# A fused two-layer graph kernel: another stage between the layers

**Trace summary.** One profiled execution on the slowest core, in us unless ns is written; L12 is line 12 of the kernel. 1 busy time (PEld: TensorE's weight loads), 2 busy tenths in 40 slices (PEclk: granted clock), 3 DMA queues, 4 the chain that ended last, 5 costly groups with the idle time before them and its releaser, 6 DMA issues.

```text
span 1786.2 us, 38950 instructions
## 1 busy us (share of the span) xinstructions
PE 1449.4 (81%) x13334; PEld 624.9 (35%) x13334; DVE 1580.5 (88%) x1609; ACT 1499.9 (84%) x1543; POOL 897.1 (50%) x667
## 2 busy tenths in 40 slices
PE   5888888888888888888888888888888343999886
PEld 3222222222222222222222222222222233989886
DVE  4999999999999999999999999999998286667666
ACT  2999999999999999999999999999999143766775
POOL 4666666666666666666666666666665011000000
PEclk8899999999999999999999999999999676999998
DMA  4111111121111111111111111111110203878664
GB/s 161 48 48 47 47 47 47 51 68 49 47 47 47 47 47 62 58 48 47 47 47 47 57 60 50 47 47 47 47 48 24 59 0 112 294 253 277 230 245 141
DMA packets 45067, 144.73 MB, mean 81 GB/s; under 512 B 5017, under 2 KB 10009, under 8 KB 44953
## 3 DMA queue, kind: packets, MB, share of 16 engines
q1 hardware_dynamic: 44952, 143.89, 24.3%
q10 hardware_dynamic: 64, 0.13, 0.0%
HBM read 141.31 MB, written 2.69 MB: 81 GB/s over the span
## 4 chain that ended last, share of the span: by engine, by line
DVE 38%; PE 33%; issue 22%; DVEq 2%; ACT 2%; DMA 1%; SPq 0%; ACTq 0%; POOL 0%; POOLq 0%
DVE big L841 33%; PE ps L564 11%; PE ps L454 11%; PE ps L461 5%; PE ps L475 5%; DVEq L839 2%; ACT big L697 1%; DVE stat L994 1%; DVE big L1072 1%; ACT big L718 0%; DVE big L1092 0%; DVE big L1004 0%; DVEq L841 0%; PE ps L434 0%; PE ps L426 0%
## 5 line engine op out<-in xcount | busy, mean ns | idle before, releaser
L841 DVE SCALAR_TENSOR_TENSOR big<-ps,low_d,fifth 128x1024 f32<-128x1024 f32 x1024 | 1232.5, 1276 | 33.5 <-PE ps L461 32.1
L618 ACT ACTIVATE big<-big,w_exp 128x1024 f32<-128x1024 f32 x1024 | 1152.0, 1144 | 79.3 <-DVE big L841 54.2
L475 PE MATMUL ps<-big,h_tile 128*32 128x256 f32 x8192 | 631.6, 392 | 3.0 <-ACT big L618 3.0
L461 PE MATMUL ps<-q_rows,pick_sb 24*128 24x512 bf16 x2048 | 399.3, 387 | 169.4 <-DVE big L841 169.4
L360 POOL TENSOR_TENSOR fifth<-fifth,adj_in 128x1024 f32<-128x1024 f32 x130 | 331.0, 2566 | 388.7 <-DVE fifth L762 388.7
L461 PEld LDWEIGHTS ps<-q_rows,pick_sb 24*128 24x128 bf16 x2048 | 96.2, 91 | 644.2 <-DVE big L841 559.4
L475 PEld LDWEIGHTS ps<-big,h_tile 128*32 128x32 f32 x8192 | 176.3, 108 | 230.9 <-issue 192.2
L367 POOL TENSOR_TENSOR rest<-rest 128x1024 bf16<-128x1024 f32 x130 | 246.8, 1898 | 10.2
L564 PE MATMUL ps<-fifth,big 128*128 (+1 forms) x2048 | 238.2, 280 | 14.3 <-DVE big L1072 14.2
L365 POOL TENSOR_TENSOR rest<-adj_in 128x1024 f32<-128x1024 f32 x130 | 245.9, 1892 | 0.0
L564 PEld LDWEIGHTS ps<-fifth,big 128*128 128x128 f32 x2048 | 236.8, 197 | 16.4 <-issue 15.3
(11 more groups left out here) (112 smaller groups left out, 336.6 us busy)
## 6 DMA issues: line engine op xcount, KB each, us to landing
adj_in<-adjT SPq DMA_DIRECT2D x130, 512.0 KB, 3.8
agg<-adjT SPq DMA_DIRECT2D x128, 512.0 KB, 4.5
big<-xT SPq DMA_DIRECT2D x4, 512.0 KB, 5.9
out<-big SPq DMA_DIRECT2D x8, 256.0 KB, 4.7
big<-pick SPq DMA_DIRECT2D x1, 512.0 KB, 7.3
q_rows<-part_dram SPq DMA_DIRECT2D x2, 192.0 KB
rows_sb<-rows SPq DMA_DIRECT2D x1, 256.0 KB, 8.1
part_dram<-big SPq DMA_DIRECT2D x4, 48.0 KB
```

Source lines behind the costliest of these rows:

```text
L461: last = nc.tensor.matmul(z_ps[:, q, b, :], pick_sb[b * HP:b * HP + QT, h, :], q_rows[b * HP:b * HP + QT, ib * IB + b * HALF:ib * IB + (b ...
L475: last = nc.tensor.matmul(acc[c * HP:(c + 1) * HP, g, b, half * QUART:(half + 1) * QUART], h_tile[:, q, g * HG + c, :], weights[:, q, g * ...
L618: nc.scalar.activation(weights[:, q, h, :], weights[:, q, h, :], ACT.Exp, scale=w_exp[:, h:h + 1]).then_inc(weight_ready, 1)
L841: nc.vector.scalar_tensor_tensor(out=weights[:, q, h, :], in0=z_ps[:, q, :, :].rearrange("p b n -> p (b n)"), scalar=low_d[:, bass.ds((jt ...
```

**Starting point.**

- median of 3 runs: 1783.41 us (1781.85 to 1786.85)
- profiled execution: 1788.0 us, span 1786.2 us
- busy share: PE, DVE, ACT, POOL: 81%, 88%, 84%, 50%
- 120 to 1300 us: DVE, POOL busy: 1151.02, 766.13 of 1180.00 us
- 1400 to 1420 us: DVE, ACT busy, PE clock: 5.97, 0.03 of 20.00 us, 0.50
- 1460 to 1480 us: DVE, ACT, PE busy, PE clock: 17.88, 7.75, 10.48 of 20.00 us, 0.83

**Task.**

```python
def layer0(x, adj, W, a_src, a_dst, edge_W, edge_b, fuse_W, fuse_b, g, b):   # N=4096, F=128, H=8, D=16
    h = (x @ W.T).reshape(N, H, D)
    s = einsum('nhd,hd->nh', h, a_src)[:, None] + einsum('nhd,hd->nh', h, a_dst)[None]
    s = s + adj[:, :, None] * edge_W[:, 0] + edge_b
    s = where(adj[:, :, None] > 0, s, -inf)
    s = softmax(where(s >= 0, s, 0.2 * s), axis=1)
    y = einsum('ijh,jhd->ihd', s, h).reshape(N, 128) @ fuse_W.T + fuse_b
    return relu(layernorm(y) * g + b)

def layer1(x, adj, H_v):
    logits = where(adj != 0, adj * (x @ H_v)[None], lowest)
    return softmax_over_edges(logits) @ x

x = layernorm(x + layer0(x, adj, ...))
out = layernorm(x + layer1(x, adj, H_v))
```

**Change tried.** The x rows are loaded into the adjacency buffers as layer 0 leaves them. For blocks 0 to 2, z goes to DRAM, back, is inverted, and the inverses are broadcast to all rows of a head (`z_wide`) while the next block runs; GpSimd multiplies the block's sums by them. The last block's z does the same inside the middle stage, with its inversion ahead of chunk 2 on DVE and on POOL (`INVERT = 2`). The last gather stands ahead of all projections (`FIRST = 0`). The projection's weights are centred in the prologue and stand twice side by side, plain for the variance and times `ln_g` for the output; so no mean is subtracted from y, and the squares are taken from PSUM. The bias goes in with the weights. Each chunk's projection has two PSUM banks, two sets in turn. Both cross-partition maxima go by a matmul with the identity and a reduction on DVE instead of a GpSimd operation. Layer 1's zero fills stand one block earlier. Redoing the middle on out-of-range data (`m = 1`) is a second copy that this input doesn't enter.

```diff
+FIRST = 0
+INVERT = 2
+CHECK = 5
...
-        x_all = big[:, 2 * N:3 * N]
+        x_all = adj_in[:, :, :].rearrange("p r n -> p (r n)")
...
-            with sp.Fori(1, STEPS // AHEAD) as kk:
+            def adj_tiles(kk):
+
                 for r in range(AHEAD):
                     sp.wait_ge(neg_ready, kk * AHEAD + r + 1)
                     sp.wait_ge(adj_mm, kk * AHEAD + r + 1)
                     sp.dma_start(adj_in[:, r, :], adjT[bass.ds(kk * (AHEAD * P) + r * P, P), :]).then_inc(adj_arrived[r], 16)
...
+            def z_leave(ib):
+
+                for g in range(NG):
+                    sp.wait_ge(agg_ready[g], ib * NH + NH)
+                    sp.dma_start(z_rows[g * HG:(g + 1) * HG, bass.ds(ib * IB, IB)], agg[D:P:HP, g, bass.ds(ib * IB, IB)]).then_inc(z_out, 16)
+
+            def z_back(ib):
+
+                sp.wait_ge(z_out, ib * (NG * 16) + NG * 16)
+                sp.dma_start(z_sb[:, bass.ds(ib * ZB, ZB)], z_rows_of(z_rows, ib)).then_inc(z_in, 16)
+
+            def z_inv_leave(ib):
+
+                sp.wait_ge(z_inv_ready, ib + 1)
+                sp.dma_start(z_rows_of(z_inv_rows, ib), z_inv[:, bass.ds(ib * ZB, ZB)]).then_inc(z_inv_out, 16)
+
+            def z_inv_wide(ib):
+
+                sp.wait_ge(z_inv_out, ib * 16 + 16)
+                sp.wait_ge(agg_n_ready, ib * NG + NG)
+                for g in range(NG):
+                    for c in range(HG):
+                        sp.dma_start(z_wide[c * HP:(c + 1) * HP, g, :],
+                                     z_inv_rows[g * HG + c:g * HG + c + 1, bass.ds(ib * IB, IB)].partition_broadcast(HP)).then_inc(z_inv_in, 16)
+
+            with sp.Fori(1, NT // AHEAD) as kk:
+                adj_tiles(kk)
+            for ib in range(1, NB):
+                kk = ib * (NT // AHEAD)
+                adj_tiles(kk)
+                adj_tiles(kk + 1)
+                z_leave(ib - 1)
+                adj_tiles(kk + 2)
+                z_back(ib - 1)
+                adj_tiles(kk + 3)
+                adj_tiles(kk + 4)
+                z_inv_leave(ib - 1)
+                adj_tiles(kk + 5)
+                z_inv_wide(ib - 1)
+                adj_tiles(kk + 6)
+                adj_tiles(kk + 7)
+            for r in range(AHEAD):
                 sp.wait_ge(neg_ready, STEPS + r + 1)
                 sp.wait_ge(adj_mm, STEPS + r + 1)
-                sp.dma_start(adj_in[:, r, :], adjT[r * P:(r + 1) * P, :]).then_inc(adj_arrived[r], 16)
-            sp.wait_ge(agg_mm[1], AGG0 + STEPS)
-            sp.dma_start(x_all.rearrange("p (t f) -> p t f", f=F), x.rearrange("(t p) f -> p t f", p=P)).then_inc(x_in, 16)
-
-            for g in range(NG):
-                sp.wait_ge(agg_ready[g], NB * NH)
-                sp.dma_start(z_rows[g * HG:(g + 1) * HG, :], agg[D:P:HP, g, :]).then_inc(z_out, 16)
-            sp.wait_ge(z_out, NG * 16)
-            sp.dma_start(z_sb[:, :], z_rows.rearrange("h (a b) -> (h a) b", b=H * N // P)).then_inc(z_in, 16)
-            sp.wait_ge(z_inv_ready, 1)
-            sp.dma_start(z_inv_rows.rearrange("h (a b) -> (h a) b", b=H * N // P), z_inv[:, :]).then_inc(z_inv_out, 16)
-            sp.wait_ge(z_inv_out, 16)
-            for g in range(NG):
-                sp.dma_start(agg[D:P:HP, g, :], z_inv_rows[g * HG:(g + 1) * HG, :]).then_inc(z_inv_in, 16)
-
-            sp.wait_ge(y_ready, 1 + NC)
+                sp.dma_start(adj_in[:, r, :].rearrange("p (t f) -> p t f", f=F), x[r * IB:(r + 1) * IB, :].rearrange("(t p) f -> p t f", p=P)).then_inc(adj_arrived[r], 16)
+            z_leave(NB - 1)
+            z_back(NB - 1)
+            z_inv_leave(NB - 1)
+            z_inv_wide(NB - 1)
+
+            sp.wait_ge(y_mm[0], NC)
+            sp.wait_ge(any_bad_ready[0], 1)
...
...
-            pool.wait_ge(prod_ready, NC)
-            pool.wait_ge(score_max_ready, 1)
-            nc.gpsimd.partition_all_reduce(score_top[:, 1:2], score_top[:, 0:1], P, RMAX).then_inc(score_top_ready, 1)
-            pool.wait_ge(bad_ready[1], 1)
-            nc.gpsimd.partition_all_reduce(out_of_range[:, 1, 1:2], out_of_range[:, 1, 0:1], P, RMAX).then_inc(any_bad_ready[1], 1)
...
+            def over_z(ib):
+
+                pool.wait_ge(z_inv_in, ib * (H * 16) + H * 16)
+                for g in range(NG):
+                    cols = agg[:, g, bass.ds(ib * IB, IB)]
+                    nc.gpsimd.tensor_tensor(cols, cols, z_wide[:, g, :], ALU.mult).then_inc(agg_n_ready, 1)
+
+            with pool.Fori(0, PAIRS // 2) as jj:
+                two_pairs(0, jj)
+            with pool.Fori(1, NB) as ib:
+                with pool.Fori(0, PAIRS // 2 - 1) as jj:
+                    two_pairs(ib, jj)
+                over_z(ib - 1)
+                two_pairs(ib, PAIRS // 2 - 1)
+            pool.wait_ge(agg_mm[1], AGG0 + STEPS)
+            for c in range(NC):
+                if c == INVERT:
+                    pool.wait_ge(z_inv_in, NB * H * 16)
+                    for b in range(NH):
+                        for g in range(NG):
+                            cols = agg[:, g, (NB - 1) * IB + b * HALF:(NB - 1) * IB + (b + 1) * HALF]
+                            nc.gpsimd.tensor_tensor(cols, cols, z_wide[:, g, b * HALF:(b + 1) * HALF], ALU.mult).then_inc(agg_n_ready, 1)
+                pool.wait_ge(res_normed[0], c * TC + TC)
+                x1_c = fifth[:, c * (TC * XW):(c + 1) * (TC * XW)].rearrange("p (t c) -> p t c", c=XW)[:, :, 0:F]
+                nc.gpsimd.tensor_tensor(sq_all[:, c * CH:(c + 1) * CH].rearrange("p (t f) -> p t f", f=F), x1_c,
+                                        rows_sb[:, 3, :].unsqueeze(1).to_broadcast([P, TC, F]), ALU.mult).then_inc(prod_ready[0], 1)
...
+            def projected(m, c):
+
+                if m == 0:
+                    pe.wait_ge(agg_n_ready, NG + (c // BC * NG + NG if c < NC - BC else (NB - 1) * NG + (c - NC + BC + 1) * NG))
+                if c >= 2:
+                    pe.wait_ge(y_normed[m], (c - 1) * TC)
+                for t in range(TC):
+                    for g in range(NG):
+                        last = nc.tensor.matmul(ps[:, 4 + c % 2 * 2 + t // 2, t % 2 * (2 * F):t % 2 * (2 * F) + 2 * F],
+                                                agg[:, g, c * CH + t * P:c * CH + (t + 1) * P], fuse_c[:, g, :],
+                                                start=g == 0, stop=g == NG - 1, skip_group_check=True)
+                last.then_inc(y_mm[m], 1)
+
+            pe.wait_ge(score_ready, SC0 + NB * PAIRS * SLOTS)
+            pe.wait_ge(fuse_ready, 1)
+            for c in range(FIRST):
+                projected(0, c)
             for n in range(8):
                 gather(NB * PAIRS - 1, 1, n, False, True)
+            for c in range(FIRST, NC):
+                projected(0, c)
+            pe.wait_ge(agg_ready[0], NB * NH)
+            pe.wait_ge(agg_ready[1], NB * NH)
+            pe.wait_ge(bad_ready[0], 1)
+            nc.tensor.matmul(ps[0:1, 0, 0:P], out_of_range[:, 0, 0:1], ident_sb[:, :], start=True, stop=True).then_inc(bad_max_mm[0], 1)
...
-            pe.wait_ge(z_inv_in, NG * 16)
-            with pe.Fori(0, NC) as c:
-                pe.wait_ge(agg_n_ready, c + 1)
-                for g in range(NG):
-                    last = nc.tensor.matmul(ps[:, g, :], sel_sb[:, :], agg[:, g, bass.ds(c * CH, CH)], start=True, stop=True)
-                last.then_inc(spread_mm, 1)
-                pe.wait_ge(agg_n_ready, c + 2)
-                pe.wait_ge(y_ready, c + 1)
-                for t in range(TC):
-                    for g in range(NG):
-                        last = nc.tensor.matmul(ps[:, 4, t * F:(t + 1) * F], agg_n[:, g, t * P:(t + 1) * P],
-                                                fuse_sb[:, g, :], start=(g == 0), stop=(g == NG - 1))
-                last.then_inc(y_mm, 1)
...
+            def zero_sums(s):
+
+                for b in range(BS):
+                    nc.tensor.matmul(ps[:, s * BS + b, 0:2 * XW], ident_sb[:, :], zero_cols[:, :], start=True, stop=False)
+
+            zero_sums(0)
+            pe.wait_ge(score_max_ready, 1)
+            nc.tensor.matmul(ps[0:1, 4, 0:P], score_top[:, 0:1], ident_sb[:, :], start=True, stop=True).then_inc(score_rows_mm, 1)
+            pe.wait_ge(score_top_ready, 1)
+            nc.tensor.matmul(ps[:, 5, 0:1], ones[0:1, :], score_top[0:1, 1:2], start=True, stop=True).then_inc(score_top_mm, 1)
...
+                    pe.wait_ge(l1_out, 1 + TB + ib * TB)
+                    zero_sums(1 - s)
...
-            for g in range(NG):
-                leave(NB - 1, g)
+            leave(NB - 1, 0)
+
+            def y_squares(m, c):
+
+                act.wait_ge(y_mm[m], c + 1)
+                for t in range(TC):
+                    last = nc.scalar.activation(junk[:, t * F:(t + 1) * F], ps[:, 4 + c % 2 * 2 + t // 2, t % 2 * (2 * F):t % 2 * (2 * F) + F],
+                                                ACT.Square, accum_out=ln_stat(0, 1, c, t))
+                last.then_inc(y_squared[m], 1)
```

(226 more changed lines are left out.)

85 lines of the change are left out of this document (26 added, 59 removed).

**After the run.** The edit saved 3.4% of the run time.

The kernel after takes 1724.53 us (1724.43 to 1725.37, 4 runs) against 1785.05 (1781.85 to 1786.85) on the same chip: ratio 0.9664, 95% interval 0.9647 to 0.9681, about 60.5 us less. The profiled spans differ by 63.4 us (1786.2 and 1722.8).

What follows compares the result with a forecast made beforehand. Between last gather and first exponential, z's DRAM round trip, then eight chunks with VectorE nearly full, set the end. An earlier start, 48 to 56 us of chunks and a 10 us tail save 50 us, less 2: 1736 us, between 1718 and 1754.

Steps and rivals of the forecast that it cites:

- The mechanism: Between last gather and layer 1's first exponential: z's round trip leaves the start, chunks shorten; first exponential 50 us earlier.
- the chunk period: Middle stage's eight chunks: dependencies and TensorE at low clock make the period 6 to 7 us, 48 to 56 for eight.
- z's way through DRAM: Start of middle stage: round trip comes off, first projection follows the gather; VectorE starts near 1396, 17 us sooner.
- TensorE's 7 us a chunk: Middle-stage chunks: where the clock stays low, TensorE takes 7 us each, helping make the period 6 to 7 us.
- VectorE's own sum of 5.3: VectorE per chunk: three 512-column passes at 0.69, four short PSUM operations, four at 0.34, small ones; about 5.3 us.
- From VectorE's first operation to the first exponential: Middle stage: VectorE starts near 1396, eight chunks and tail follow, first exponential at about 1460.
- the allowance for GpSimd's and the prologue's added operations: GpSimd's some 5 us of multiplications in each of three blocks and VectorE's few prologue operations cost 2 us together.
- The first projection: Behind the last gather, at about 1387.4: twice the columns, so 3.6 us at half clock becomes about 7.
- Chunk 2: Last block's round trip through z costs VectorE about 5 us ahead of chunk 2, otherwise covered.
- From the last score to the first exponential: Tail keeps its serial chain; the 5 us wait for GpSimd's maximum becomes about 2, 10 us in all.
- The slower side: Added transfers and multiplications hold up edge tiles; three blocks each lose over 18 us, about 1790 us; slower had chance 0.01.

**Why the prediction was right, and where its sizes were off.**

The prediction gave 1736 us with a range of 1718 to 1754; the time is 1724.5. Faster was right. The saving was forecast at 47 us and is 60. The mechanism held, an earlier start and shorter chunks; the chunk period was sized too long.

**The main cause.** Less VectorE work per chunk is the largest part that a run shows by itself. The old chunks repeated every 10.1 us, the new ones every 4.82. With 4.0 us of VectorE work per chunk put back on unused tiles the kernel took 1757.9 us, 33.4 more. With the same number of added operations on half the columns it took 1746.9, and the period was 4.82, 6.77 and 8.37 us with none, half and all of the added columns. In each of the two, some 8 us are side effects of the added code (5 us of a stop behind a branch, 3 us in layer 1). The work by itself is worth about 22 to 25 us.

**The covered round trip.** The prediction took z's way through DRAM off the start of the stage. With the last block's trip alone put back in front of all projections the kernel took 1741.3 us, 16.8 more. The trip and the VectorE work both put back gave 1774.5, 50.0 more: the parts add. For the start the prediction had forecast 17 us (VectorE near 1396 instead of 1413); it was 20 (1393.3).

**The rest, argued from the traces.** About 16 us are in neither run: with both put back the kernel was still 10.1 us faster than the old one, and it held a stop of some 6 us that came with the added code. The trace with both put back, set against that of the old kernel, places them:

| | before | both put back |
|---|---|---|
| last gather to first projection | 33.4 | 24.6 |
| first projection to last score | 90.1 | 81.2 |
| last score to first exponential, without the added stop | 7.1 | 4.9 |

In the first row the main difference is the trip itself. For the last block alone, with both put back, it took 13.2 us from the later of its two stores to the last landing (1387.88 to 1401.07); in the old kernel the z of all four blocks took 20.1 us from the stores to the last landing (1388.43 to 1408.53):

```profile
1387.88 1.82 DMA z_rows<-agg
...
1397.70 3.37 DMA z_wide<-z_inv_rows
...
1404.76 3.76 DMA agg<-z_inv_rows
```

The first two rows are of the kernel with both put back, the last is of the old one. The multiplication by the inverses differs little (4.9 us on GpSimd there, 5.7 from the old spreading at 1408.85 to the first projection at 1414.50). So taking the whole trip out of the start of the stage is worth more than the 16.8 us: some 24 by an estimate (16.8 and the 6.9 by which the trip was longer), about as much as the VectorE work. In the second row the chunks still repeated every 8.37 us with the work put back and not every 10.1. The three differences sum to 20 us in the profiles; the old kernel's profiled execution, at 1788.0 us, lay 3.4 above the median of the runs beside these. No run undid one of these differences alone.

**The step that failed.** It is the size of the chunk period. "Dependencies and, where the clock stays low, TensorE's 7 us a chunk make the period 6 to 7 us, so 48 to 56 us for eight." The steady period was 4.82 us, and VectorE's own sum of 5.3 was closer; over all chunks, with the delays around the last block's z and the range check, the mean was 5.8 (40.4 us for seven, between the first and the last start of the reciprocal that opens VectorE's chunk). From VectorE's first operation to the first exponential 64 us were forecast (1396 to 1460, the low end of the prediction's own terms, which give 63 to 71) and 55.6 passed; with the 2.7 us of the earlier start that is the 11 us missed in this stage. The other 2 us are the allowance for GpSimd's and the prologue's added operations. The first projection took 3.67 us and not 7: the gather ran into it without a gap, and the granted clock over it was 1.00. Where a wait of 19 us for z came before it, in the kernel with the trip put back, the same matmuls took 6.67 us at a granted clock of 0.55, as forecast. Later, with gaps between the projections, the granted clock was 0.75 and a projection took 5.3 us, and it still held up no VectorE operation, because two sets of PSUM banks let it run beside VectorE. With the second set taken away the kernel took 1737.7 us, 13.2 more, and VectorE waited for the squares' root in five more chunks. The prediction counted TensorE's time into a period in which it ran in VectorE's shadow.

The Trainium skill, "TensorE: Matmul & The Clock Gate", "Part 1: The HAM clock gate", has the array at 1.2 or 2.4 GHz by how busy it was before. The two times for the same matmuls, 3.67 us at a granted clock of 1.00 and 6.67 at 0.55, agree with that.

**What was sized nearer.** Chunk 2 was forecast to pay 5 us for the last block's z. In the trace of the new kernel VectorE waited 2.83 us for it, 1.16 for a product that stood behind GpSimd's multiplications, and lost 2.9 us where those multiplications slowed its own operations, 6.9 in all. GpSimd's multiplications in layer 0 (6 of 2.38 us) cost nothing that shows: the last gather starts at 1381.47 instead of 1381.12. From the last score to the first exponential 4.9 us passed instead of 7.1, 2.2 less where 3 were forecast. The slower side, edge tiles held up by added transfers, did not occur.

**The order of the last gather**, ahead of all projections, brings nothing by itself: with two projections ahead of it the kernel took 1722.3 us (ratio to the old kernel 0.965, 0.9631 to 0.9669, against 0.9664).

**What to carry to other kernels.**

Where one engine is nearly full over a stage, count that engine's operations first; each 512-column pass less was worth about as much as it lasted, once per chunk, as long as the other engines had a second set of buffers to run in its shadow. A serial round trip costs its full length only at the place where nothing else can run: in front of the chunks the last block's trip cost 16.8 us more than inside them. Take TensorE's time at the lower clock into a sum only where it stands idle before the work and no other engine covers it: the same matmuls took 3.67 us straight behind the gather and 6.67 behind a wait of 19 us.

**What was not expected of the hardware.**

GpSimd's multiplications slow some VectorE operations that run beside them, and not others. Timeline of the kernel after:

```profile
1412.01 3.99 DVE L1177 TENSOR_SCALAR fifth<-big,stat 128x128 f32<-128x128 f32 x4
1412.12 5.03 POOL L482 TENSOR_TENSOR agg<-agg,z_wide 128x512 f32<-128x512 f32 x4 [2.46 <-DMA z_wide<-z_inv_rows]
...
1416.12 1.12 DVE L1159 SCALAR_TENSOR_TENSOR big<-ps,stat,rows_sb 128x128 f32<-128x128 f32 x4
```

L1177, four VectorE operations with one SBUF tile each, takes 1.11 us elsewhere and 3.99 beside GpSimd's multiplications L482; L1159, which reads one of its tiles from PSUM, stayed at 1.12. With VectorE work put back, its four additions of two SBUF tiles took 6.15 us beside the same multiplications and 2.49 elsewhere. With the second set of PSUM banks taken away the multiplications ran beside other operations: L1164, with two SBUF tiles, took 1.76 us instead of 0.68, and the sum L1167, with one, stayed at 0.69. The Trainium skill, "GPSIMD Engine Reference", section 1 "Specifications", says that GpSimd shares its SBUF interfaces with VectorE, with contention for VectorE instructions in a 2-port mode or with two SBUF inputs. The additions and L1164 agree, with two SBUF inputs each; no row shows in which mode L1177 runs.

A skipped block can be followed by a stop. Behind the last chunk VectorE jumps over the block for out-of-range data. It was idle there for 1.30 us in the kernel after, for 1.29 in the three variants without added instructions, and for 6.25, 6.51 and 7.29 us in the three with 40 more VectorE instructions ahead of the jump, whatever their columns. The Trainium skill, "Runtime: NRT & Kernel Launch", section "Instruction fetch mechanics", says that a taken branch to a page that is not at hand has to fetch it first. The stop fits that; no run here separated it from another cause.
